# Fewer threshold trials, a re-ordered first pair, and maxima placed between the operations of a look at a row tile

**Profiler page.** One profiled execution on the slowest core, in us unless ns is written; L12 is line 12 of the kernel. 1 busy time (PEld: TensorE's weight loads), 2 busy tenths in 40 slices (PEclk: granted clock), 3 DMA queues, 4 the chain that ended last, 5 costly groups with the idle time before them and its releaser, 6 DMA issues.

```text
span 1507.3 us, 29809 instructions
## 1 busy us (share of the span) xinstructions
PE 1233.6 (82%) x9162; PEld 1040.8 (69%) x9162; DVE 1345.2 (89%) x7093; ACT 923.7 (61%) x1974; POOL 351.2 (23%) x584
## 2 busy tenths in 40 slices
PE   8889999999997979998996958639891966729685
PEld 4767777777795978877886857538781856628685
DVE  5779998988967989899999989999998999989994
ACT  4688788788756565656665544626763654536653
POOL 0322132122112331321223102103330223203131
PEclk9999999999998989998998988869995987959897
DMA  5100000000022522230323130302221130301230
GB/s 194 47 2 2 2 2 2 2 2 2 2 92 85 179 103 92 93 136 3 137 91 93 47 137 2 137 1 92 92 96 42 47 137 1 138 1 51 88 85 8
DMA packets 16592, 96.44 MB, mean 64 GB/s; under 512 B 1251, under 2 KB 8930, under 8 KB 9730
## 3 DMA queue, kind: packets, MB, share of 16 engines
q1 hardware_dynamic: 16384, 94.14, 17.8%
HBM read 92.43 MB, written 1.70 MB: 62 GB/s over the span
## 4 chain that ended last, share of the span: by engine, by line
DVE 64%; PE 20%; ACT 7%; issue 7%; POOL 1%; DVEq 1%; DMA 0%; SPq 0%; ACTq 0%; POOLq 0%
DVE cand L816 20%; DVE junkC L867 15%; PE bank L602 11%; DVE E L1201 6%; PE bank L581 5%; DVE E L1203 3%; ACT E L679 2%; PE bank L542 2%; DVE slots L930 2%; DVE sub L1031 2%; DVE st L877 2%; DVE junkS L867 1%; ACT blkT L704 1%; DVE st L878 1%; DVE st L875 1%
## 5 line engine op out<-in xcount | busy, mean ns | idle before, releaser
L704 ACT ACTIVATE blkT<-bank 128x512 f32<-128x512 f32 (+1 forms) x728 | 407.4, 565 | 397.2 <-PE bank L581 393.2
L602 PEld LDWEIGHTS bank<-X,blkT 128*128 128x128 f32 x2704 | 332.0, 193 | 109.6 <-ACT blkT L704 71.2
L816 DVE MAX8 cand<-E 128x8 f32<-128x32 f32 (+1 forms) x2992 | 388.6, 189 | 18.2 <-ACT E L653 17.6
L602 PE MATMUL bank<-X,blkT 128*128 128x128 f32 (+1 forms) x2704 | 378.6, 283 | 16.4 <-ACT blkT L704 15.2
L581 PE MATMUL bank<-ident,E 128*128 128x128 f32 x1144 | 187.9, 290 | 187.3 <-DVE E L1203 187.3
L867 DVE SCALAR_TENSOR_TENSOR junkC<-cand,st 128x128 f32<-128x128 f32 (+2 forms) x416 | 279.1, 679 | 2.8
L581 PEld LDWEIGHTS bank<-ident,E 128*128 128x128 f32 x1144 | 147.7, 152 | 190.4 <-DVE E L1203 189.1
L581 PE MATMUL bank<-ident,S 128*128 128x128 f32 x1560 | 240.9, 274 | 12.2 <-POOL S L439 12.2
L542 PE MATMUL bank<-kT,Q 64*128 64x512 f32 (+1 forms) x728 | 198.5, 614 | 8.2 <-ACT E L653 7.6
L602 PE MATMUL bank<-YF,blkT 128*128 128x128 f32 x1352 | 187.5, 282 | 14.8 <-ACT blkT L704 14.8
L602 PEld LDWEIGHTS bank<-YF,blkT 128*128 128x128 f32 x1352 | 166.7, 194 | 47.3 <-ACT blkT L704 34.6
(11 more groups left out here) (220 smaller groups left out, 1349.7 us busy)
## 6 DMA issues: line engine op xcount, KB each, us to landing
S<-in_adj_dram SPq DMA_DIRECT2D x50, 1663.5 KB, 7.0
S<-in_adj_dram SPq DMA_DIRECT2D x2, 1455.6 KB, 8.4
X<-in_x_dram SPq DMA_DIRECT2D x6, 256.0 KB, 4.9
out_dram<-H SPq DMA_DIRECT2D x1, 1408.0 KB
S<-in_adj_dram SPq DMA_DIRECT2D x2, 194.9 KB, 9.5
u_in<-in_L_gnn_U_dram SPq DMA_DIRECT2D x4, 64.0 KB, 9.6
out_dram<-H SPq DMA_DIRECT2D x1, 128.0 KB
w_in<-in_L_gnn_W_dram SPq DMA_DIRECT2D x2, 32.0 KB, 2.1
```

Source lines behind the costliest of these rows:

```text
L602: m = pe.matmul(bank[int(u.acc)][:, 0:width], blkT[:, slot, b * P:(b + 1) * P], rhs[:, j, 0:width], start=(j == 0), stop=(j == NT - 1))
L704: act.activation(blkT[:, slot, 0:w], BLK[early][slot][:, 0:w], ACT.Copy).then_inc(blk_done, 1)
L816: v.max(cand[:, par, xx, 8 * r:8 * r + 8], E[where_e[self.s, self.p]][:, xx, r * w:min((r + 1) * w, N)]).then_inc(s_max, 1)
```

**Starting point.**

- time, median of 3 runs: 1511.83 us (1508.19 to 1513.77)
- the profiled execution, its own time: 1509.09 us
- its span: 1507.3 us
- TensorE busy: 1233.6 us (82%)
- VectorE busy: 1345.2 us (89%)
- ScalarE busy: 923.7 us (61%)
- GpSimd busy: 351.2 us (23%)
- chain of waits, by engine: VectorE 64%, TensorE 20%, ScalarE 7%, issue 7%
- granted TensorE clock, mean: 0.916

**Reference program.**

```python
def top_p_attention(X, W1, W2, W3):
    logits = (X @ W1.T @ W2.T) @ (X @ W3.T).T
    probs = softmax(logits)
    sp = sorted(probs, descending, each row)
    cs = cumsum(sp)
    keep = cs - sp < 0.9               # ties in order of index
    A = probs * keep
    return A / max(A.sum(-1), 1e-12)

R = (S + I) / rowsum                   # S = adj, 3327 x 3327
Xf = Xa = X
for n in range(2):
    A = top_p_attention(Xa, W1, W2, W3)
    Xf = R @ Xf
    Xa = A @ Xa
    Z = Z + Xf @ U1[n].T + Xa @ U2[n].T
h = layernorm(X + Z) * ln_g + ln_b
out = layernorm(x + h)
```

**Modification.** In the second step the range of thresholds begins higher (a least share of exp(-0.8) = 0.449 instead of 0.1), so that its logarithm is 9.01 instead of 10.51, and it is halved 6 times instead of 7 before the slots are taken; three of these trials instead of two use the five leading ranks. A coarse window is thereby 9.01 / 64 wide in the logarithm, and was 10.51 / 128. The first step's search keeps its numbers. In the schedule, one adjacency unit moves from before the first pair to the second step, and the exponentials of the second pair stand among the units before the first pair instead of behind them. In the second step the maxima of the next pair that are left when the flag is read are now done in the branches: all of them ahead of `settle` where no tile failed; otherwise 38 for each tile, one behind each waiting operation of the look (or together where that tile needs no look), and the rest around the second flag.

```diff
--- before.py
+++ after.py
@@ -29,15 +29,18 @@
     assert STEPS == 2 and NT % 2 == 0
 
 
-    LOG_RANGE = float(np.log(NP / DROP) + 0.1)
+
+
+    LEAST_SHARE = [DROP, float(np.exp(-0.8))]
+    LOG_RANGE = [float(np.log(NP / f) + 0.1) for f in LEAST_SHARE]
     RUN = [13 * P // 8, P // 4]
     NRUN = [NP // r for r in RUN]
     NC = [8 * n for n in NRUN]
-    COARSE = [6, 7]
+    COARSE = [6, 6]
     FINE = [0, 3]
 
-    FIRST, RANKS = 2, 5
-    FACT = [float(np.exp(LOG_RANGE / 2 ** (k + 1))) for k in range(max(c + f for c, f in zip(COARSE, FINE)))]
+    FIRST, RANKS = 3, 5
+    FACT = [[float(np.exp(g / 2 ** (k + 1))) for k in range(c + f)] for g, c, f in zip(LOG_RANGE, COARSE, FINE)]
     SLACK = 2e-6
     BIG = 1e30
     PARTS = 8
@@ -50,14 +53,15 @@
     K_FULL = 42
     QUARTERS = 4
     READ_BEHIND = 8
+    HELD, LAST_HELD = 38, 2
     QW = NP // QUARTERS
     HALF = [NP // 2, N - NP // 2]
 
 
 
 
-    START_R, TURN_R = 3, 8
-    STEP_R = [4, 3] * 5 + [3, 3, 0]
+    START_R, TURN_R = 2, 8
+    STEP_R = [4, 3] * 6 + [0]
 
     EARLY = (NT - 4) // CH, (NT - 2) // CH
     assert START_R + TURN_R + sum(STEP_R) == 2 * NT
@@ -117,7 +121,9 @@
         add_unit(b, "R", 0, n)
     for c in range(NCH):
         b.emit[c] = (0, 1, c)
-    b.exps[1] = [(0, 0, k) for k in range(5)]
+    b.first_exps = [(0, 0, k) for k in range(5)]
+    for k in range(5):
+        b.exps[NCH + 2 + k] = [(0, 1, k)]
     for p in range(NPAIR):
         more = p + 2 < NPAIR
         b = new_body(True, 0, p, 0)
@@ -134,9 +140,7 @@
         else:
             for c in range(EARLY[0], EARLY[1]):
                 b.emit[NCH + c - EARLY[0]] = (1, 0, c)
-        if p == 0:
-            b.first_exps = [(0, 1, k) for k in range(5)]
-        elif p + 1 < NPAIR:
+        if 0 < p < NPAIR - 1:
             b.first_exps = [(0, p + 1, 4)]
     b = new_body(False, 1, -1, 0)
     for n in range(TURN_R):
@@ -800,13 +804,14 @@
                 def __init__(self, s, p):
                     self.s, self.p, self.n = s, p, 0
                     self.total = 2 * NRUN[s]
+                    self.limit = self.total
 
                     self.order = [((min((r + 1) * RUN[s], N) - 1) // BANK, xx, r) for r in range(NRUN[s]) for xx in range(2)]
                     self.order.sort()
 
                 def step(self, count=1):
                     for _ in range(count):
-                        if self.n == self.total:
+                        if self.n == self.limit:
                             return
                         c, xx, r = self.order[self.n]
                         if self.n == 0 or self.order[self.n - 1][0:2] != (c, xx):
@@ -822,6 +827,12 @@
                 def finish(self):
                     self.step(self.total - self.n)
 
+                def again(self):
+
+                    other = Runs(self.s, self.p)
+                    other.n = self.n
+                    return other
+
                 def chunk(self, c):
 
                     self.step(sum(1 for o in self.order if o[0] <= c) - self.n)
@@ -889,7 +900,7 @@
 
             def search(link, s, par):
                 n = NC[s]
-                C, F = COARSE[s], FINE[s]
+                C, F, fact = COARSE[s], FINE[s], FACT[s]
 
                 def c(xx):
                     return cand[:, par, xx, 0:n]
@@ -908,15 +919,15 @@
                 link.post(v.tensor_scalar(two(DROPZ), z, DROP, None, ALU.mult))
                 link.post(v.tensor_scalar(two(LEAST), z, 1e-12, None, ALU.mult))
                 link.post(v.tensor_tensor(two(BUDGET), csum[:, par, :], z, ALU.subtract))
-                link(v.tensor_scalar(two(THR), z, DROP * FACT[0] / NP, None, ALU.mult))
+                link(v.tensor_scalar(two(THR), z, LEAST_SHARE[s] * fact[0] / NP, None, ALU.mult))
                 link.post(v.tensor_tensor(two(BUDGET), two(BUDGET), two(DROPZ), ALU.add))
                 if s:
-                    trials(link, leading, leading_scratch, FACT[0:FIRST], FACT[FIRST])
+                    trials(link, leading, leading_scratch, fact[0:FIRST], fact[FIRST])
                     link.post(v.tensor_tensor(two(BUDGET), two(BUDGET), csum_low[:, par, :], ALU.add))
-                trials(link, c, scratch, FACT[FIRST if s else 0:C], FACT[C] if F else 1.0)
-                up = FACT[C - 1] / (FACT[C] if F else 1.0)
+                trials(link, c, scratch, fact[FIRST if s else 0:C], fact[C] if F else 1.0)
+                up = fact[C - 1] / (fact[C] if F else 1.0)
                 if F:
-                    link.post(v.tensor_scalar(two(COARSE_LO), two(THR), (1.0 - SLACK) / FACT[C], None, ALU.mult))
+                    link.post(v.tensor_scalar(two(COARSE_LO), two(THR), (1.0 - SLACK) / fact[C], None, ALU.mult))
                 link(v.tensor_scalar(two(S2), two(THR), up * (1.0 + SLACK), None, ALU.mult))
                 for xx in range(2):
                     link.post(below(scratch(xx), c(xx), one(S2, xx), one(LOWW, xx)))
@@ -946,8 +957,8 @@
                     def scratch(xx):
                         return junkS[:, xx, :]
 
-                    trials(link, c, scratch, FACT[C:C + F], 1.0)
-                    link(v.tensor_scalar(two(S2), two(THR), FACT[C + F - 1] * (1.0 + SLACK), None, ALU.mult))
+                    trials(link, c, scratch, fact[C:C + F], 1.0)
+                    link(v.tensor_scalar(two(S2), two(THR), fact[C + F - 1] * (1.0 + SLACK), None, ALU.mult))
                     link.post(below(scratch(0), c(0), one(S2, 0), one(LOWW, 0)))
                     link(below(scratch(1), c(1), one(S2, 1), one(LOWW, 1)))
 
@@ -1010,9 +1021,9 @@
             def load_flag(n):
                 return dve.value_load(flag_i[n:n + 1, 0:1], min_val=0, max_val=3)
 
-            def level(e, xx):
-
-                link = Chain(s_slow)
+            def level(e, xx, runs):
+
+                link = Chain(s_slow, runs, 1)
                 w, half = NP // SUB, NP // 2
                 line = junkC[:, :, :].rearrange("p x n -> p (x n)")
                 same = junkS[:, :, :].rearrange("p x n -> p (x n)")
@@ -1021,7 +1032,7 @@
                 link(v.tensor_reduce(one(COUNT, xx), junkS[:, xx, :], AX.X, ALU.add))
                 link(v.tensor_scalar(one(COUNT, xx), one(COUNT, xx), 1.0, None, ALU.max))
                 link(v.reciprocal(one(COUNT, xx), one(COUNT, xx)))
-                link(v.tensor_scalar(one(COUNT, xx), one(COUNT, xx), AIM * LOG_RANGE / 2 ** COARSE[1], 1.0, ALU.mult, ALU.add))
+                link(v.tensor_scalar(one(COUNT, xx), one(COUNT, xx), AIM * LOG_RANGE[1] / 2 ** COARSE[1], 1.0, ALU.mult, ALU.add))
                 link(v.scalar_tensor_tensor(out=one(HI, xx), in0=one(THR, xx), scalar=1.0 - SLACK, in1=one(COUNT, xx),
                                             op0=ALU.mult, op1=ALU.mult))
                 for h in range(2):
@@ -1174,7 +1185,7 @@
                     if p + 1 < NPAIR:
                         runs.step(READ_BEHIND)
                     code = load_flag(0)
-                    if p + 1 < NPAIR:
+                    if p + 1 < NPAIR and s == 0:
                         runs.finish()
 
                     def by_tile():
@@ -1205,16 +1216,36 @@
 
 
                     with dve.If(code < 1):
+                        if s and p + 1 < NPAIR:
+                            runs.again().finish()
                         settle()
                     with dve.If(code > 0):
                         if s:
+
+                            slow = [load_flag(1 + xx) for xx in range(2)]
                             for xx in range(2):
-                                with dve.If(load_flag(1 + xx) > 1):
-                                    level(e, xx)
-                            link = Chain(s_slow)
+                                share = min(HELD, runs.total - runs.n) if p + 1 < NPAIR else 0
+                                with dve.If(slow[xx] > 1):
+                                    held = runs.again() if share else None
+                                    if share:
+                                        held.limit = held.n + share
+                                    level(e, xx, held)
+                                    if share:
+                                        held.step(runs.n + share - held.n)
+                                if share:
+                                    with dve.If(slow[xx] < 2):
+                                        runs.again().step(share)
+                                    runs.n += share
+                            link = Chain(s_slow, runs if p + 1 < NPAIR else None, LAST_HELD)
                             reduce_flags(link)
+                            if p + 1 < NPAIR:
+                                runs.step(READ_BEHIND)
                             dve.wait_ge(s_slow, link.n)
+                            if p + 1 < NPAIR:
+                                runs.step(READ_BEHIND)
                             left = load_flag(0)
+                            if p + 1 < NPAIR:
+                                runs.finish()
```

**Estimate beforehand.** VectorE was taken to set the pace in the second step until TensorE binds. Search 42, look 18 and start 10, less 18 for a failing tile and 5 for TensorE, gave 47 us saved: 1465 us, range 1438 to 1500.

**After the run.** Run time went down by 3.6%.

| | median, us | ratio to before, 95% interval |
|---|---|---|
| before, beside the runs of after | 1510.01 (4 runs) | |
| after | 1455.99 (1453.89 to 1457.09, 4 runs) | 0.9638 [0.9612, 0.9663] |

The account below looks back on a forecast made before the run.

Parts of the forecast that it names:

- The search: Second step: two short and five long trials become three and three, saving 3.2 us a pair, 42 us in 13 pairs.
- The price of a trial: Search: 1.95 us for a trial on five leading ranks, 2.59 us on all 832 candidates; 16.85 us becomes 13.62.
- TensorE binds in some pairs: Pairs with four adjacency units: TensorE's 64 to 66 us against a new VectorE period near 65 may give back 5 us.
- The look: Pairs with a look: four fifths of the moved maxima hidden, 3.5 us a pair after branches, about 18 us in six.
- the 1 us that was charged: Look: added branches cost about 1 us a pair, taken off 4.6 us of hidden maxima.
- The start: First step: one adjacency unit leaves (6.6 us) and the second pair's exponentials no longer hold up ScalarE; 10 us together.
- One more failing tile: Search slots: the wider window may put more than eight values in one part, failing one more tile; about 18 us lost.
- The strongest case for slower: Wider window makes rows fail in five tiles beyond today's six, not one; adds 72 us, giving 1537 us; slower overall 0.08.

**Why the prediction was right, and where its terms were off.**

The forecast was 1465 us in a range of 1438 to 1500, faster with a chance of 0.87; the kernel takes 1455.99 us. The main cause of the gain is the shorter search in the second step: with that part alone the kernel before took 1477.84 instead of 1512.75 us, 34.9 us of a gain of 54 to 57 us (the runs of the kernel before beside the kernel after had a median of 1510.01 us). The other two parts were measured by undoing one at a time: without the new treatment of the look the kernel takes 1470.0 us (14.0 us of gain), without the new start 1464.58 us (8.6 us). That the forecast came within 9 us is in part luck: the gains were put 11 us too high, and a charge of 18 us for a failing tile, which did not come, more than made up for it.

- **The search, forecast at 42 us, measured at 35.** The price of a trial was right: two short and five long trials became three and three, which was put at 3.2 us a pair, and the stretch from a search to its flag shrank by 3.3 us a pair with the search alone. In 12 pairs that is 39.4 us. The count was wrong: all 13 pairs were counted, but the last one's search is not on the path. From pair 11's `settle` on, the end hangs on TensorE's units and on the normalizations that ScalarE and GpSimd do in turns, so the 3.4 us saved in the last search bought nothing. Of the 39.4 us, 34.1 us were left at pair 11's `settle`; 4.8 us went into the stretches between a `settle` and the next search.
- **TensorE binds in some pairs, forecast to give back 5 us: of the right kind, and near that size; the 35 us already contain it.** In pairs 1 and 3 TensorE is at work on four adjacency units of the pair before; in the kernel after, TensorE is busy 65.3 of pair 3's 68 us, and VectorE waits 2.9 us for the exponentials at the end of each of the two pairs (over the second step 6.3 us, before 1.9). From search to search pair 3 stayed at 68 us and pair 1 went from 70.4 to 68.2, while pair 2, with three units of the pair before, went from 69.0 to 64.0 us.
- **The look, forecast at 18 us, measured at 14.** The forecast was about 3 us in each of the six pairs with a look, by maxima of the next pair hidden between the look's operations. The step that a maximum between dependent operations is nearly free held: the operations stand 0.19 us apart without one and 0.20 us with one. The branches cost more than the 1 us that was charged: idle time without a releaser at them is 20.5 us in the six pairs after (14.1 and 6.4 us) and 10.4 us with the maxima put back ahead of the branches, 1.7 us a pair more. In pair 0 of the second step, where most maxima had been done during the search, the flag part became 3.9 us longer, of which 3.2 us were saved again before the next search.
- **The start, forecast at 10 us, measured at 8.6.** One adjacency unit left the first step and the second pair's exponentials were moved. The second pair's search of the first step begins at 73.2 instead of 82.3 us, with a wait of 0.4 instead of 9.5 us for the exponentials, and the first search of the second step at 457.1 instead of 466.0 us. That reached the end, although the unit that was moved makes TensorE some 6 us late for pair 11. No run separates the unit from the exponentials.
- **One more failing tile, charged with 18 us: it did not come.** Six looks ran before and six after. This is the step that was wrong in the sum, and it hid the sizes of the others: without it the sum would have been 65 us against 54 measured. The danger itself was real and sized too small. With the old range of thresholds and the new number of trials, so that the window is 0.164 instead of 0.141 wide, there were eight looks, and one tile that its look could not decide went into the full search: 1768.13 us, 17% slower than before. At 0.28 there were eleven looks and again one full search: 1812.95 us. The strongest case for slower was put at 1537 us, with looks alone; a single full search costs 289 us (from the second flag of pair 5 to its `settle`). So the raised lower end of the range, which changes no operation and for which the prediction has no term of its own, is what lets the kernel drop a trial on this input: without it the window is 0.164 and the kernel is slower than before.

What no run settles: which test marks the rows that fail (values lost in a run or in one of the eight parts of the slots, or more than eight values in the last window); whether the old range fails by the width of its windows or by the place of their edges, which moved as well; and why the look could not decide one tile of pair 5 in the two wider kernels (the upper limit that the look sets itself is worked out from the same width and grew with it).

**What to carry to other kernels.**

Where a cheap search has an expensive way out, price the way out first: here the old range, whose window is wider by a sixth, turned a gain of 54 us into a loss of 254, with the same operations in every pair that does not fail. When one engine's work is cut in a loop of pairs, read off for each pair which other engine has slack, and strike out the last iteration if another chain sets the end behind it. Small independent operations between dependent ones are close to free, but a branch that has to be taken to place them is not (here 1.7 us a pair).

**What the runs showed of the hardware.**

- An operation of GpSimd that meets VectorE's pass over a whole row (3.69 us, a multiplication that reads E twice) ends only when the pass does: with the shorter search alone the addition of a part to H took 3.93 us at the end of the kernel, where the median of its group is 0.46 us, and a scaling of 128x2 elements 3.15 instead of 0.19 us. On the Trainium skill's page "SBUF — State Buffer", section "Who interferes with whom", a VectorE instruction with two SBUF inputs contends with a GpSimd instruction that reads SBUF. By the Trainium skill's same page, section "SBUF: two separate sides", whichever of the two starts first holds the shared ports for its whole instruction and the other is blocked; the trace agrees with its 3.93 and 3.15 us. The held operations stand in the chain of waits that ended last, one in the kernel before, two with the shorter search alone, and one in the kernel after. So a saving elsewhere that shifts GpSimd's last normalizations against VectorE's last passes changes the end by about 3 us for each, an estimate from 3.93 less 0.46 and 3.15 less 0.19 us.
- Idle time of VectorE at a branch, without a releaser in the profile, was up to 3.2 us in most pairs with a look and 6.29 us in the first one. No run here shows what it consists of. Loading of instructions is a candidate: in the kernel after, the instruction queue q14, which moves a block about every 10 us in the second step, moved one during six of the seven such waits of 1.5 us or more; during the seventh (1.59 us) it moved none, and with the maxima put back ahead of the branches it did so during three of six waits.
